# Expert outputs scattered to their token's place instead of gathered back, in a one-core attention and mixture-of-experts kernel

### What is the reference?

```python
x = x + xattn(layernorm(x), ctx, ctx, ...)        # softmax(q k^T / 4) v, then the output projection
n = layernorm(x)
g = sigmoid(n @ gate_w + gate_b)
values, index = top_k(g, k=2); values = values / sum(values)
all_outputs = (silu(n @ experts_wg) * (n @ experts_wu)) @ experts_wd     # per expert
y = sum(values * take(all_outputs, index))
return x + n + mlp(n, shared_wg, shared_wu, shared_wd) + y
```

### Which lines change?

Rows of the expert tables become 258 wide: column 256 carries twice the token's number, column 257 its first expert (`label`, two GpSimd operations a batch). `expert_out` becomes one table of two rows a token, in token order, with spare rows behind it. At each fourth tile VectorE works out the destination rows from these columns (`which`, `place_rows`, `set_rows`), and GpSimd stores each tile with one indirect store; rows that a tile repeats or that only fill it go to the spare rows. The old `place_rows` and the gathers go; the last stage reads its pair's 512 rows with one ordered load. The parts become 96 and 32 batches (208 and 80 tiles). Last-stage pairs are interleaved from tile step 214 on, 46 by the end of the tiles and 18 after them. The weights of tile i+1 are copied in step i, into four and six buffers instead of two and four; outputs have eight buffers instead of four.

```diff
-    SPLIT = 104
+    SPLIT = 96
...
-    LAST0 = PART_TILES[0] + LAG + 2
+    LAST0 = PART_TILES[0] + LAG + 3
+    HELD = 2
+    WIDE = D + 2
...
-            due = max(0, n + 1 - LAST0) * (SPLIT // 2) // (TILES + LAG + 1 - LAST0)
+            due = max(0, n + 1 - LAST0) * (SPLIT // 2 - HELD) // (TILES + LAG + 1 - LAST0)
...
     sync:
-                if y.exists():
-                    ...
-                    sp.dma_start(ys_dram[part][row:row + P, :], ye[y.slot4][:]).then_inc(ye_out[y.slot4], 16)
+            def load_y(q):
+                if 2 * q.number in FIRST:
+                    part = FIRST.index(2 * q.number)
+                    for n in range(8):
+                        sp.wait_ge(ye_out[n], (TILE0[part] + PART_TILES[part]) // 8 * 16)
+                after(sp, S["part2_done"], q.before(4))
+                sp.dma_start(y_back[q.slot4],
+                             ys_dram[bass.ds(q.number * (4 * P), 4 * P), :].rearrange("(j p k) d -> p j (k d)", j=2, k=TOP_K)
+                             ).then_inc(y_in[q.slot4], 16)
...
     gpsimd:
+            def label(b):
+                after(pool, S["xn2_done"], b)
+                g.iota(xn2[b.slot4][:, D:D + 1], pattern=[[0, 1]], base=TOP_K * P * b.number, channel_multiplier=TOP_K,
+                       allow_small_or_imprecise_dtypes=True)
+                after(pool, S["expert_done"], b)
+                g.tensor_copy(xn2[b.slot4][:, D + 1:D + 2],
+                              expert_all[:, bass.ds(b.number, 1), 0:1].rearrange("p a b -> p (a b)")
+                              ).then_inc(S["labelled"], 1)
...
-            def place_rows(part):
-                ...
-            def gather(i):
-                ...
-                for k, (dst, signal) in enumerate(((first, first_in), (second, second_in))):
-                    column = i.number * TOP_K + k
-                    g.indirect_dma_start(dst[i.slot8], None, ys_dram[part][:, :], bass.IndirectOffsetOnAxis(
-                        ap=out_row[:, column:column + 1], axis=0)).then_inc(signal[i.slot8], 16)
+            def tile_step(i):
+                d = i.before(LAG)
+                if d.exists():
+                    after(pool, S["dest_done"], four_of(d))
+                    after(pool, S["ye_done"], d)
+                    g.indirect_dma_start(
+                        ys_dram[:, :], bass.IndirectOffsetOnAxis(
+                            ap=dest[four_of(d).slot4][:, d.slot4:d.slot4 + 1], axis=0),
+                        ye[d.slot8], None).then_inc(ye_out[d.slot8], 16)
...
     vector:
+            def stage(i):
+                ...
+                if place == 0:
+                    words = read_registers(...)
+                ...
+                after(dve, S["ge_made"], i.before(4))
+                v.tensor_copy(now_gu[i.slot4]..., eg_sb[:, bass.ds(e, 1), :, :]...)
+                after(dve, S["ye_made"], i.before(6))
+                v.tensor_copy(now_d[i.number % 6], ed_sb[:, bass.ds(e, 1), :]...).then_inc(S["staged"], 1)
...
             def tile_step(i):
                 t = i.before(1)
-                if i.exists():
-                    ...
-                    after(dve, S["ge_made"], i.before(2))
-                    v.tensor_copy(now_gu[i.slot]..., eg_sb[...])
-                    after(dve, S["ye_made"], i.before(4))
-                    v.tensor_copy(now_d[i.slot4], ed_sb[...]).then_inc(S["staged"], 1)
+                if i.number == 0:
+                    stage(i)
+                if i.slot4 == 0 and i.exists():
+                    which(i)
+                if i.before(-1).exists():
+                    stage(i.before(-1))
+                if i.slot4 == 0 and i.exists():
+                    place_rows(i)
                 if t.exists():
                     ...
+                if i.slot4 == 0 and i.exists():
+                    set_rows(i)
```

More of the change, by code:

```diff
@@ L68, in quad_of, with four_of @@
     return Batch(batch.turn, batch.offset // 4, batch.batches // 4, batch.unroll // 4)
+def four_of(tile):
+    return Batch(0, tile.number // 4, tile.batches // 4, 4)
 def pair_of(batch):
@@ L126, in xattn_moe_kernel @@
     FILLS = 4
-    TABLE_STEPS = 20
+    TABLE_STEPS = 16
     COLUMN_STEPS = 16
@@ L158, in for_experts_and_last @@
             last_step(Batch(0, q, PAIRS, 4))
-    xs_dram = [nc.dram_tensor(f"expert_in{n}", [E * REGION[n], D], fp32).ap() for n in range(PARTS)]
-    ys_dram = [nc.dram_tensor(f"expert_out{n}", [PART_TILES[n] * P, D], fp32).ap() for n in range(PARTS)]
+    xs_dram = [nc.dram_tensor(f"expert_in{n}", [E * REGION[n], WIDE], fp32).ap() for n in range(PARTS)]
+    ys_dram = nc.dram_tensor("expert_out", [TOP_K * TOKENS + (TILES + TOP_K) * P, D], fp32).ap()
     x1_dram = nc.dram_tensor("after_attention", [TOKENS, D], fp32).ap()
@@ L216, in xattn_moe_kernel @@
         spare_pool, spare_dve = two("spare_pool", [P, 1]), two("spare_dve", [P, 1])
-        x_sb = [sb(f"x_sb{n}", [P, D]) for n in range(8)]
+        x_all = sb("x_all", [P, 8, WIDE])
+        x_sb = [x_all[:, n, :] for n in range(8)]
         x_res = [sb(f"x_res{n}", [P, D]) for n in range(8)]
@@ L240, in xattn_moe_kernel @@
         x1 = two("x1", [P, D])
-        xn2 = [sb(f"xn2_{n}", [P, D]) for n in range(4)]
+        xn2 = [sb(f"xn2_{n}", [P, WIDE]) for n in range(4)]
         xn2_t = two("xn2_t", [P, DC, P])
@@ L255, in xattn_moe_kernel @@
         count_int, tiles_int = two("count_int", [P, E], i32), two("tiles_int", [P, E], i32)
[L256 to L259, removed]
         ones_e = sb("ones_e", [P, E])
@@ L264, in xattn_moe_kernel @@
         sums = [sb(f"sums{n}", [P, 3, TC[n]]) for n in range(PARTS)]
-        table_col = [sb(f"table_col{n}", [P, 2, TC[n]]) for n in range(PARTS)]
+        table_col = [sb(f"table_col{n}", [P, 3, TC[n]]) for n in range(PARTS)]
         turn_tab = sb("turn_tab", [1, 2 * sum(TURNS)], i32)
         packed = [[sb(f"packed{g}_{n}", [1, TURNS[g], 2]) for n in range(2)] for g in range(PARTS)]
-        expert_row = sb("expert_row", [1, TURN * (sum(TURNS) + 2)])
+        expert_row = sb("expert_row", [P, TURN * (sum(TURNS) + 2)])
         row_tab = [sb(f"row_tab{n}", [1, TC[n] * P], i32) for n in range(PARTS)]
-        zeros = sb("zeros", [P, D])
+        zeros = sb("zeros", [P, WIDE])
+        dest = [sb(f"dest{n}", [P, 4], u32) for n in range(4)]
+        place = two("place", [P, 4])
+        aside = sb("aside", [P, TILES])
         gate_sum = sb("gate_sum", [P, BATCHES])
@@ L280, in xattn_moe_kernel @@
         he_t = carved(k_room[0], 0, 2, (P, I))
-        now_gu = carved(v_room, 10 * D, 2, (P, DC, 2 * I))
-        now_d = carved(v_room, 14 * D, 2) + carved(k_room[0], 2 * I + 4 * D, 2)
-        ye = carved(k_room[0], 2 * I, 4)
+        now_gu = carved(probs[0][:].rearrange("p r c t -> p (r c t)"), 0, 4, (P, DC, 2 * I))
+        now_d = carved(v_room, 10 * D, 6)
+        ye = carved(probs[1][:].rearrange("p r c t -> p (r c t)"), 0, 8)
         tsh, gsh, hsh_t = (carved(v_room, 4 * n * I, 2, (P, 2 * I)) for n in range(3))
-        out_row = sb("out_row", [P, BATCHES * TOP_K], u32)
         pair = (P, 2, D)
-        first, second = carved(q_room[0], 0, 8), carved(q_room[1], 0, 8)
+        y_back = [two_rows for room in q_room for two_rows in carved(room, 0, 2, (P, 2, TOP_K * D))]
         xn3, part = carved(k_room[1], 0, 2, pair), carved(k_room[1], 4 * D, 2, pair)
@@ L345, in xattn_moe_kernel @@
         xe_in = [sem(f"xe_in{n}") for n in range(8)]
-        ye_out = [sem(f"ye_out{n}") for n in range(4)]
+        ye_out = [sem(f"ye_out{n}") for n in range(8)]
         total_out = [sem(f"total_out{n}") for n in range(2)]
         x1_in = [sem(f"x1_in{n}") for n in range(4)]
-        first_in, second_in = ([sem(f"{name}{n}") for n in range(8)] for name in ("first_in", "second_in"))
+        y_in = [sem(f"y_in{n}") for n in range(4)]
         block = stack.enter_context(nc.Block())
@@ L374, in load_x @@
             def load_x(n):
-                sp.dma_start(x_sb[n.slot8][:], rows(x, n)).then_inc(x_in[n.slot8], 16)
+                sp.dma_start(x_sb[n.slot8][:, 0:D], rows(x, n)).then_inc(x_in[n.slot8], 16)
             def load_ctx(q):
@@ L463, in load_tile @@
                 after(sp, S["xe_turned"], i.before(8))
+                after(sp, S["place_done"], four_of(i.before(8)))
                 sp.dma_start(xe[i.slot8][:], xs_dram[part][bass.ds(first_rows[n % 4], P), :]
@@ L467, in tile_step @@
             def tile_step(i):
-                ahead, y = i.before(-8), i.before(LAG + 1)
+                ahead = i.before(-8)
                 if ahead.exists():
@@ L490, in last_step @@
                     load_x1(ahead)
+                if i.exists():
+                    load_y(i)
                 if o.exists():
@@ L553, in _ @@
                        allow_small_or_imprecise_dtypes=True)
-            g.memset(zeros[:], 0.0)
+            g.memset(zeros[:, 0:D], 0.0)
+            g.iota(zeros[:, D:D + 1], pattern=[[0, 1]], base=TOP_K * TOKENS + TILES * P, channel_multiplier=TOP_K,
```

(95 more changed lines are left out.)

58 lines of the change are left out of this document (21 added, 37 removed).

### Where does the old version spend its time?

The page is one execution under the profiler, slowest core; times in us unless marked ns, Lnnn a source line. Parts: engine busy times, 40 slices in busy tenths (PEclk is TensorE's granted clock), DMA queues, the critical chain, the costliest instruction groups (busy, mean ns, idle before and its releaser), DMA issues.

```text
span 1828.4 us, 59342 instructions
## 1 busy us (share of the span) xinstructions
PE 1734.7 (95%) x18454; PEld 1332.4 (73%) x18454; DVE 1520.8 (83%) x6052; ACT 1089.8 (60%) x2657; POOL 920.8 (50%) x1448
## 2 busy tenths in 40 slices
PE   5999999999999999999999978999999999999976
PEld 3666666766666666666666657888888888888854
DVE  5799999999999999999999887877777768888865
ACT  2566656566666656565665544555555567777764
POOL 2355555555555555555555446960000027777776
PEclk9999999999999999999999998999999999999998
DMA  6766676777776777666666533555555569888875
GB/s 185 208 188 184 178 218 197 201 210 195 200 210 189 210 199 201 200 179 194 184 184 186 151 92 128 152 152 160 163 161 159 160 197 270 271 262 265 255 216 175
DMA packets 260059, 351.42 MB, mean 192 GB/s; under 512 B 35107, under 2 KB 226980, under 8 KB 251556
## 3 DMA queue, kind: packets, MB, share of 16 engines
q1 hardware_dynamic: 235172, 280.49, 52.7%
q0 software_dynamic: 24576, 67.14, 12.7%
HBM read 196.50 MB, written 150.99 MB: 190 GB/s over the span
## 4 chain that ended last, share of the span: by engine, by line
PE 75%; POOL 12%; issue 6%; DVE 3%; DMA 2%; ACT 1%; SPq 0%; DVEq 0%; POOLq 0%; ACTq 0%
PE b L1141 41%; PE ps_s L1141 22%; POOL q_room L615 12%; PE b L1219 3%; PE ps_s L1309 2%; PE b L1183 2%; DVE neg_max L816 2%; PE b L1205 1%; PE ps_s L1214 1%; PE b L1210 1%; DMA q_room<-expert_out,out_row 1%; ACT xn_t L630 1%; DMA halves<-qk_lo 0%; ACT qk_hi L685 0%; DMA halves<-qk_hi 0%
## 5 line engine op out<-in xcount | busy, mean ns | idle before, releaser
L615 POOL DMA_INDIRECT q_room<-expert_out,out_row x256 | 252.9, 988 | 344.2 <-DMA expert_out<-k_room 266.4
L533 POOL TENSOR_TENSOR mv<-ve,minus_half 128x1 f32<-128x1 f32 x256 | 142.7, 558 | 411.5 <-DVE ve L786 411.5
L1141 PE MATMUL ps_s<-xn_t,v_room 128*128 128x128 f32 x2304 | 311.2, 279 | 28.7 <-ACT xn_t L630 20.0
L1141 PEld LDWEIGHTS ps_s<-xn_t,v_room 128*128 128x128 f32 x2304 | 282.3, 193 | 39.7 <-ACT xn_t L630 23.5
L816 DVE TENSOR_REDUCE neg_max<-ps_s 128x8 f32<-128x1024 f32 x256 | 300.2, 1214 | 5.9 <-PE ps_s L1141 5.9
L642 ACT ACTIVATE probs<-ps_s 128x1024 f32<-128x1024 f32 x256 | 248.1, 1021 | 71.0 <-PE ps_s L1141 71.0
L546 POOL DMA_INDIRECT expert_in<-xn,slot_int x256 | 259.0, 1012 | 45.2 <-issue 44.9
L711 ACT ACTIVATE xn_t<-ps_s 128x128 f32<-128x128 f32 x288 | 79.8, 277 | 168.7 <-PE ps_s L1141 168.5
L1074 DVE COPY v_room<-eg_sb 128x512 f32 x288 | 126.4, 439 | 38.9 <-PE ps_s L1141 32.7
L630 ACT ACTIVATE k_room<-b 128x256 f32<-128x256 f32 x288 | 110.4, 383 | 67.0 <-PE b L1141 62.3
L1141 PE MATMUL b<-xn_t,gu_sb 128*128 128x256 f32 x512 | 128.3, 396 | 22.4 <-DVE v_room L1121 22.3
(11 more groups left out here) (164 smaller groups left out, 3937.8 us busy)
## 6 DMA issues: line engine op xcount, KB each, us to landing
x_sb<-expert_in SPq DMA_DIRECT2D x288, 128.0 KB, 2.5
expert_out<-k_room SPq DMA_DIRECT2D x288, 128.0 KB
k_room<-halves SPq DMA_DIRECT2D x128, 256.0 KB, 4.1
q_room<-halves SPq DMA_DIRECT2D x128, 256.0 KB, 3.8
halves<-qk_hi SPq DMA_DIRECT2D x192, 128.0 KB
x_sb<-in_x SPq DMA_DIRECT2D x128, 128.0 KB, 3.3
c_t<-in_ctx_t SPq DMA_DIRECT2D x32, 512.0 KB, 4.4
halves<-qk_lo SPq DMA_DIRECT2D x128, 128.0 KB
```

What stands on the lines that cost most here:

```text
L533: g.tensor_tensor(target[b.slot][:, 2:3], source[b.slot][:], minus_half[:], ALU.pow).then_inc(done, 1)
L615: g.indirect_dma_start(dst[i.slot8], None, ys_dram[part][:, :], bass.IndirectOffsetOnAxis(ap=out_row[:, column:column + 1], axis=0)).then_ ...
L1141: return t.matmul(dst, left, right, start=first, stop=last, skip_group_check=shared)
```

### How fast was the old version?

| | before |
|---|---|
| median of the timed executions | 1830.18 us |
| the profiled execution's own time | 1830.19 us |
| its span in the profile | 1828.4 us |
| PE busy | 1734.7 us (95%) |
| DVE busy | 1520.8 us (83%) |
| ACT busy | 1089.8 us (60%) |
| POOL busy | 920.8 us (50%) |
| DMA | 351.42 MB, mean 192 GB/s |

### What was predicted before the run?

TensorE was taken to bound the kernel nearly everywhere, so only its idle stretches could be won. 1830 - 14 (end) - 16 (tiles alone) + 2 (labels) = 1802, less 3 for a fuller clock: 1799 us, between 1781 and 1822.

### Did it help?

New time over old: 0.9844, so faster.

The changed kernel takes 1802.47 us (median; 1801.24 to 1803.95) against 1831.21 us for the kernel before on the same chip: ratio 0.9844, 95% interval 0.9831 to 0.9857, about 28.7 us or 1.6% less. Its profiled execution has a span of 1800.4 us.

A forecast was written before the change was run, and what follows sets the result against it.

The forecast's parts named there:

- The gathers set the pace of the end, and their going saves 14 us.: Last stretch: GpSimd's 256 indirect loads at 988 ns take about 331 us, almost all from 1490 us on; removing them saves 14 us.
- Moving the boundary shifts work but not TensorE's sum: Boundary between the parts, and start of the pairs: moving them leaves TensorE's total work unchanged; no term in the sum.
- TensorE is 98% busy beside the gathers, so only its idle stretches can be won.: End, with tiles alongside: TensorE busy 49.09 of 50 us, so only idle time counts, 26 us of it from 1750 us on.
- The look-ahead hides 19 us of waits in the tiles alone, I count 16.: Tiles alone, 383 us: TensorE's weight loads wait 19 us for VectorE's late copies; copying a tile earlier saves 16 us.
- The destination arithmetic fits in VectorE's slack.: Tiles: three tiny VectorE operations per four tiles fit in its slack of 14.6 of 50 us; no cost counted.
- The labels cost 2 us.: Attention: two small operations a batch added to a half-busy GpSimd lose 2 us.
- A fuller clock at the end gives 3 us: End: granted clock, 0.90 and 0.88 from 1750 us on, becomes fuller and saves 3 us more.
- 18 bare pairs at 3.5 us, by what the DMA engines can move.: End: 18 bare pairs instead of 12 move 1.05 MB each at 300 GB/s, 3.5 us a pair against TensorE's 3.3.
- The way named for a slower end: Attention: labels and rows not of 1024 bytes cost 0.3 us in each of 128 steps, 38 us, giving 1837; slower 0.11.

### Why was the prediction right in time and only partly in its reasons?

The forecast was 1799 us in a range of 1781 to 1822; measured were 1802.47 us. The sum came out because its errors partly cancelled: up to the first tile 7.0 us were lost where 2 were forecast, the tiles alone won 13.4 where 16 were, and the end won 21.6 where 14 and 3 for the clock were. And the forecast credited the end to the going of the gathers alone; without the look-ahead the end was only 7.0 us shorter than before (358.6 for 365.6 from tile 208 of 288 to VectorE's last sum).

**Main cause.** Two things had to come together. One is the look-ahead: VectorE copies the expert weights of tile i+1 in step i, so TensorE no longer waits for late copies. The other is that the end may not be one unbroken run of 256 gathers that starts late, and two parts of the change do that, each by itself: the earlier boundary, or the rewrite with indirect stores and ordered loads. Times, where the kernel before takes 1831 to 1833 us on the same chips:

| what the kernel has | us |
|---|---|
| boundary at 96 alone, no look-ahead | 1830.17 |
| look-ahead alone, boundary at 104 | 1817.05 |
| look-ahead and boundary at 96, still gathering | 1803.59 |
| look-ahead and rewrite, boundary at 104 | 1798.59 |
| all three: the change | 1802.47 |
| rewrite and boundary at 96, no look-ahead | 1835.52 |

So the look-ahead is worth 33 us in the changed kernel and 15.5 alone. On top of it the rewrite wins about 18 us at boundary 104 (ratios to the kernel before 0.9826 and 0.9923) and nothing clear at 96, where both ratios are 0.9844. The rewrite stands here for all that the change has besides look-ahead and boundary: labels, wide rows, indirect stores, ordered loads, more output buffers and the later start of the pairs. It was not run at 104 without the look-ahead.

That the copies were late is seen at each tile's gate and up products: without the look-ahead they start 0.10 us after the end of VectorE's second weight copy for that tile at 41 of tiles 8 to 207 before (32 in the changed kernel without the look-ahead), and in nearly every stretch of the end with two tiles between two pairs (10 of 10 before, 28 of 28 with the boundary alone, 28 of 29 in the changed kernel without the look-ahead). With it the copies end 0.15 us or more ahead, in the tiles alone mostly 1.3 to 2.1, and no product starts on the heels of one.

What the late copies and the gathers cost is seen when the end is cut from one pair's first product on TensorE to the next one's. With one tile's products between them such a stretch takes 4.58 us in the median in all kernels. With two tiles it can take 6.12, without a tile (a bare pair) 4.11:

```
us                        two tiles: count, median, sum, over 6.12 each   bare: count, sum, over 4.11 each
before                         10    6.60     68.2     7.0                  16    80.1    14.3
boundary alone                 28    6.49    184.8    13.5                  19    86.6     8.5
look-ahead alone               10    6.15     61.6     0.4                  16    79.2    13.4
look-ahead and boundary        28    6.12    171.6     0.2                  19    86.2     8.1
changed                        29    6.12    176.6    -0.9                  21    87.3     1.0
changed, boundary at 104       11    6.12     67.3     0.0                  18    74.2     0.2
changed, no look-ahead         29    6.53    191.3    13.8                  21    87.3     1.0
```

The late copies cost about 0.4 us in each stretch with two tiles, the gathers 8 to 14 us in the bare pairs. The earlier boundary alone makes 28 stretches with two tiles out of 10 and so gives back 6.5 us at the late copies where it wins 5.8 at the gathers. It began them 26 us earlier, and GpSimd then waited 30 us for VectorE to free buffers. With the look-ahead alone the gathers also held up the stretches with one tile, by 7.5 us in all.

**"The gathers set the pace of the end, and their going saves 14 us."** Half right. They did set the pace of the old end: with the look-ahead alone it came 334.9 us after the first gather, 336.6 before, and GpSimd waited for hardly anything but its own issue in between. But starting them earlier lifts that nearly as well. Against the old kernel with look-ahead and boundary, the rewrite wins 7.9 us from tile 208 to the last sum (344.0 for 351.9) and 0.7 us in the first eight tiles, and loses 5.4 us before tile 0 and 2.2 us in tiles 8 to 208 (no more than two kernels with the same work differ there): 1 us in all. With the boundary at 104 it wins 23.2 us from tile 208 on (341.2 for 364.4), more than the 14 forecast. The 7.9 us fit the gathers' cost in the bare pairs, 7.1 us and another 2.8 in the last pair (from its first product to the last sum 9.06 us for 6.30), less 2.2 us because the changed kernel leaves two more pairs to follow the tiles bare.

**"Moving the boundary shifts work but not TensorE's sum", taken as nothing.** Wrong in both directions: once the look-ahead was in, it won 13.5 us with the gathers (1803.59 for 1817.05), and without them it cost 3.9 (1802.47 for 1798.59).

**"TensorE is 98% busy beside the gathers, so only its idle stretches can be won."** This step failed: stretches with two tiles and one pair took about 6.5 us and can take 6.12, which is 7.0 us in the kernel before and 13.5 with the boundary at 96. TensorE's timelines of one such stretch, before and changed:

```profile
1555.90 1.89 PE L1141 MATMUL b<-xn_t,gu_sb 128*128 128x256 f32 x8
...
1560.91 0.38 PE L1309 MATMUL ps_s<-ident,x_sb 128*128 128x128 f32 x2
1561.43 1.13 PE L1141 MATMUL ps_s<-xn_t,v_room 128*128 128x128 f32 x8
1562.40 1.89 PE L1141 MATMUL b<-xn_t,gu_sb 128*128 128x256 f32 x8
```

```profile
1556.85 1.89 PE L1185 MATMUL b<-xn_t,gu_sb 128*128 128x256 f32 x8
...
1561.86 0.38 PE L1369 MATMUL ps_s<-ident,x_all 128*128 128x128 f32 x2
1562.08 1.06 PE L1185 MATMUL ps_s<-xn_t,probs 128*128 128x128 f32 x8
1562.97 1.89 PE L1185 MATMUL b<-xn_t,gu_sb 128*128 128x256 f32 x8
```

The second tile's gate and up products start 0.52 us after its transposes, where 0.22 will do, and take 0.08 us longer. They start 0.1 us after the end of VectorE's two weight copies for that tile (1561.33 us), which VectorE began only behind the pair's last sum:

```profile
1560.10 0.68 DVE L1127 TENSOR_TENSOR v_room<-b,k_room 128x512 f32<-128x512 f32 x1
1560.70 0.41 DVE L1074 COPY v_room<-eg_sb 128x512 f32 x1
1561.03 0.30 DVE L1077 COPY k_room<-ed_sb 128x256 f32 x1
```

The profile marks no wait there, and the modelled spans of the matmuls cover most of the gap, so the busy share hid it. At boundary 96 the look-ahead wins all of it (184.8 to 171.6 us). The forecast gave the look-ahead nothing in the end.

**"The look-ahead hides 19 us of waits in the tiles alone, I count 16."** Near: 13.4 us from tile 0 to tile 208 (4.7 in the first eight, 8.7 after). With look-ahead alone the old kernel's tiles 8 to 208 took 327.0 us for 335.7. Tiles follow each other at 1.55 us in every kernel; what shrinks is one step in eight, behind VectorE's read of the expert numbers: 2.3 to 2.6 us before, 1.95 after, in tiles 48 to 88.

**"The destination arithmetic fits in VectorE's slack."** Only because of the look-ahead. With it, 200 tiles take 327.0 us with the arithmetic and 324.8 to 327.0 without. Without it they take 342.7 us with the arithmetic (and the indirect stores and wide rows that came with it) and 335.7 us without: 7 us, of which wide rows alone made 0.5. The step after the read is then 2.68 us long. VectorE's slack of 14.6 in 50 us is an average; what counted was whether its copy came in time.

**"The labels cost 2 us."** The labels cost at most about 1 us: from the second batch to the fifty-third each step is 8.2 us in both kernels, and the first tile is 7.0 us late, 6.1 with wide rows and no labels. But 6.7 us were lost in one stall at 72 to 84 us. The old kernel with wide rows and no labels lost 6.2 us up to its second batch's value and took 1837.76 us, 7.0 us more. The way named for a slower end, rows no longer of 1024 bytes, was thus real, at the start and not as 0.3 us in every step.

**"A fuller clock at the end gives 3 us."** Not shown. The granted clock from 1750 to 1800 us did rise from 0.90 to 0.99. But GpSimd set the pace there before, and bare pairs that nothing held up took 4.11 us before as after, so no run tells what the clock alone was worth.

**"18 bare pairs at 3.5 us, by what the DMA engines can move."** Each takes 4.11 us, at a DMA share of 0.68 from 1730 to 1795 us: not bandwidth but a chain through three engines. The changed kernel's timeline of one such pair:

```profile
1762.02 1.97 PE L1185 MATMUL b<-xn_t,gu_sb 128*128 128x256 f32 x8 [0.84 <-DVE v_room L1165]
...
1764.02 0.38 ACT L744 ACTIVATE v_room<-b 128x256 f32<-128x256 f32 x1 [1.11 <-PE b L1185]
...
1764.44 0.42 DVE L1153 SCALAR_TENSOR_TENSOR v_room<-v_room,b 128x256 f32<-128x256 f32 x1 [1.17 <-ACT v_room L744]
...
1764.78 0.87 DVE L1159 SCALAR_TENSOR_TENSOR k_room<-q_room,kept,k_room 128x256 f32<-128x256 f32 x2
...
1765.57 0.41 DVE L1165 SCALAR_TENSOR_TENSOR v_room<-v_room,b 128x256 f32<-128x256 f32 x1
...
1766.13 1.96 PE L1185 MATMUL b<-xn_t,gu_sb 128*128 128x256 f32 x8 [0.84 <-DVE v_room L1165]
```

Product, tanh on ScalarE, VectorE's product, VectorE's weighted row in between, VectorE's second product, and only then TensorE again. From sum to sum the last eleven pairs took 4.9 us each before, with gathers, and 3.95 after (the last one is short, as no pair follows it). Among tiles a pair adds 6.12 less two tiles of 1.55, that is 3.0 us, as the tiles fill the chain. That is about 1 us less than bare, and four bare pairs fewer fit the 4 us by which the changed kernel with the boundary at 104 was faster (argued from these numbers; the number of bare pairs was not varied alone).

### What carries over to other kernels?

When a change has several parts, the one with the plainest story need not be the one that pays. Here a copy one step earlier and one boundary constant gave the whole 29 us; the rewrite of how outputs travel added no clear gain to them (1 us). With the boundary left alone the rewrite was worth about 18 us on top of the look-ahead: two parts that lift the same limit are not to be added up. Test the cheap parts on the old kernel first, alone and together, for the boundary alone gave nothing.

A busy share of 98% is not proof of full pace: compare the time of one repeat of the pattern with the best such stretch. Matmuls in a window can be compared only where the mix of work is the same: with the boundary at 104 the changed kernel ran 316 in 50 us and with it at 96 it ran 322, both without idle time. And an average slack says nothing of an operation ahead of a copy that another engine is about to wait for; the look-ahead makes that slack usable, so it comes before any added work.

### What did the runs show of the hardware?

Rows 8 bytes longer cost 6 to 7 us once: in the stretch of the fills, 40 to 84 us, the queue of the plain transfers kept the DMA engines equally busy (73 to 74%) but they moved 211 GB/s before, 194 with wide rows alone and 183 in the changed kernel. The median packet of 1024 bytes took 46 ns before; with wide rows one of 1032 bytes took 51 ns. Rows at a pitch of 1032 bytes begin on a multiple of 256 bytes only once in 32. The Trainium skill, "DMA: Bandwidth & Descriptors", section "How a descriptor splits into AXI transactions", says that a descriptor which does not start at such an address is fetched from the boundary below it, with the unused bytes still costing beats. It says so of reading, while the fills write these rows; the rates agree in direction, but no run varied the alignment alone. Outside the fills the same rows cost nothing seen: 200 tiles took 336.2 us with wide rows, 335.7 without.

GpSimd's indirect transfers of 128 rows have one price in both directions, whatever ran beside them: 972 to 1023 ns in the mean in all eight kernels, with 0.3 us between two gathers that waited for nothing.
